# Interleaving the first sequence's tokens over its four tiles, and loading them with two transfers

## What was changed

Tile t of sequence 0 now holds tokens t, t + 4, t + 8 and so on, so partition p holds four neighbouring tokens. Their rows are adjacent in memory, and one transfer brings two tiles in pieces of 1 KB: one on each queue in place of two each. The function `in_order` gives a view of a row of 512 tokens by tile, which for sequence 0 steps over four elements (16 bytes). f1 writes XH and XL through that view, f3 reads YC through it, and a2 reads the angles through it; sequence 1 stays as it was. The stores of sequence 0 write every fourth row.

```diff
+        def in_order(b, row):
+            return row.rearrange("p (q t) -> p t q", t=QT) if b == 0 else row.rearrange("p (t q) -> p t q", t=QT)
...
-            for m in range(0, QT, 2):
-                sp.dma_start(X[:, m, :], xv[:, m, :]).then_inc(ld[f"x0{m}"], 16)
+            xq = x[0:S, :].rearrange("(p t) d -> p t d", t=QT)
+            sp.dma_start(X[:, 0:TP, :], xq[:, 0:TP, :]).then_inc(ld["x00"], 16)
...
+            oq = out[0:S, :].rearrange("(p t) d -> p t d", t=QT)
             for t in range(NT):
                 sp.wait_ge(y_ready, t + 1)
-                sp.dma_start(ov[t], Y[:, t, :]).then_inc(stored, 16)
+                rows = oq[:, t, :] if t < QT else ov[t]
+                sp.dma_start(rows, Y[:, t, :]).then_inc(stored, 16)
...
-                        mm = turn(W[:, c * P:(c + 1) * P], YC[:, c, t * P:(t + 1) * P])
+                        mm = turn(W[:, c * P:(c + 1) * P], in_order(b, YC[:, c, :])[:, t, :])
...
-            for m in range(1, QT, 2):
-                act.dma_start(X[:, m, :], xv[:, m, :]).then_inc(ld[f"x0{m}"], 16)
+            act.dma_start(X[:, TP:QT, :], xq[:, TP:QT, :]).then_inc(ld["x01"], 16)
...
-                    act.activation(XH[:], W[:, 0:S], ACT.Copy).then_inc(xqt_upper, 1)
+                    act.activation(in_order(b, XH[:]), W[:, 0:S].rearrange("p (t q) -> p t q", t=QT), ACT.Copy).then_inc(xqt_upper, 1)
...
-                    dve.wait_ge(ld[f"x0{m}"], 16)
+                    dve.wait_ge(ld[f"x0{m // TP}"], 16)
...
-                    dve.tensor_tensor(XL[:], W[:, 0:S], XH[:].bitcast(F32), ALU.subtract).then_inc(xqt_ready, 1)
+                    dve.tensor_tensor(in_order(b, XL[:]), W[:, 0:S].rearrange("p (t q) -> p t q", t=QT), in_order(b, XH[:].bitcast(F32)),
+                                      ALU.subtract).then_inc(xqt_ready, 1)
...
-                    at = item[2] * N
-                    link_all([dve.scalar_tensor_tensor(out=RC[:, k, :], in0=W[:, k * N:(k + 1) * N],
-                                                       scalar=col(("bq", "bqs")[k]), in1=K[:, o + at:o + at + N],
+                    at, tiles = item[2] * N, slice(item[2] * TP, (item[2] + 1) * TP)
+                    link_all([dve.scalar_tensor_tensor(out=RC[:, k, :].rearrange("p (t q) -> p t q", t=TP),
+                                                       in0=W[:, k * N:(k + 1) * N].rearrange("p (t q) -> p t q", t=TP),
+                                                       scalar=col(("bq", "bqs")[k]), in1=in_order(b, K[:, o:o + S])[:, tiles, :],
                                                        op0=ALU.add, op1=ALU.mult) for k, o in enumerate((K_CQ, K_SQ))])
```

More of the change, by code:

```diff
@@ L285, in mega_kernel @@
         Y = X
-        names = ["x00", "x01", "x02", "x03", "x1", "ctx", "cols", "wq", "wk", "wv", "ident", "const", "rope", "wout", "ffn", "l1", "moe"]
+        names = ["x00", "x01", "x1", "ctx", "cols", "wq", "wk", "wv", "ident", "const", "rope", "wout", "ffn", "l1", "moe"]
         ld = {n: sem(f"ld_{n}") for n in names}
@@ L817, in _ @@
         def _(act):
-            xv = x.rearrange("(t p) d -> p t d", p=P)
-            for m in range(1, QT, 2):
-                act.dma_start(X[:, m, :], xv[:, m, :]).then_inc(ld[f"x0{m}"], 16)
+            xq = x[0:S, :].rearrange("(p t) d -> p t d", t=QT)
+            act.dma_start(X[:, TP:QT, :], xq[:, TP:QT, :]).then_inc(ld["x01"], 16)
             act.dma_start(CT, ctx.rearrange("(b c) d -> c b d", b=B)).then_inc(ld["ctx"], 16)
```

## The computation

```python
x = x + tanh(g_xattn[0]) * L0_xattn(ctx, layernorm(x))   # 8 heads; queries: tokens, keys: ctx + tokens
x = x + tanh(g_ffn[0]) * L0_ffn(layernorm(x))            # quantised linear, conv over 3 tokens, silu, quantised linear
x = x + tanh(g_xattn[1]) * L1_xattn(layernorm(x), ctx)   # 16 heads, rotary angles on queries and keys
x = x + tanh(g_ffn[1]) * L1_ffn(layernorm(x))            # 8 experts, top 2, and a shared one

def L0_ffn(x):
    h = bit_linear(x, w1)                                # quantises x per token
    h = conv1d(h.T, conv_w, padding=1).T + conv_b        # along the tokens
    return bit_linear(silu(h), w2)
```

## Baseline

| | |
|---|---|
| time, median of 3 | 264.71 us (264.69 to 265.05) |
| profiled execution | 264.35 us, span 262.4 us |
| PE busy | 254.0 us, 97% |
| PEld busy | 189.2 us, 72% |
| DVE busy | 217.1 us, 83% |
| ACT busy | 192.2 us, 73% |
| chain that ended last | PE 70%, DVE 18%, ACT 5%, issue 5% |
| DMA from 2.8 to 8.0 us | 207 GB/s, engines busy 0.69 of the time |
| TensorE clock | 1.0 of full speed granted |

### Its profile

The page is one execution under the profiler, slowest core; times in us unless marked ns, Lnnn a source line. Parts: engine busy times, 40 slices in busy tenths (PEclk is TensorE's granted clock), DMA queues, the critical chain, the costliest instruction groups (busy, mean ns, idle before and its releaser), DMA issues.

```text
span 262.4 us, 5607 instructions
## 1 busy us (share of the span) xinstructions
PE 254.0 (97%) x1869; PEld 189.2 (72%) x1869; DVE 217.1 (83%) x534; ACT 192.2 (73%) x463; POOL 31.1 (12%) x53
## 2 busy tenths in 40 slices
PE   7899999999999999999999999989999999999996
PEld 3568779779779878868787788767657565575675
DVE  5599979866766698998999787889899999899861
ACT  1689887788658678697899966179998699834551
POOL 3000002000000010201100102020003110424130
PEclk9999999999999999999999999999999999999999
DMA  6293491300400004300300000000000000000001
GB/s 184 56 239 97 95 343 32 90 4 0 95 1 1 2 0 101 86 0 4 92 4 0 0 2 0 4 0 1 2 0 4 4 1 0 2 9 4 21 10 40
DMA packets 8848, 10.70 MB, mean 41 GB/s; under 512 B 1115, under 2 KB 5877, under 8 KB 8821
## 3 DMA queue, kind: packets, MB, share of 16 engines
q1 hardware_dynamic: 7792, 9.70, 13.7%
q10 hardware_dynamic: 1029, 0.65, 0.8%
HBM read 4.99 MB, written 0.52 MB: 21 GB/s over the span
## 4 chain that ended last, share of the span: by engine, by line
PE 70%; DVE 18%; ACT 5%; issue 5%; POOL 1%; DVEq 0%; ACTq 0%; POOLq 0%
PE slot L518 19%; PE slot L608 13%; PE slot L589 6%; PE slot L590 6%; PE slot L564 3%; PE slot L615 3%; DVE mx L1152 3%; PE slot L570 2%; PE slot L761 2%; PE slot L755 2%; DVE RB L1157 2%; ACT S L910 2%; PE slot L706 2%; PE slot L749 2%; PE slot L579 2%
## 5 line engine op out<-in xcount | busy, mean ns | idle before, releaser
L1046 DVE TENSOR_REDUCE nm<-slot 128x1 f32<-128x589 f32 x64 | 47.6, 766 | 9.7 <-PE slot L590 9.3
L838 ACT ACTIVATE PR<-slot,nm 128x589 f32<-128x589 f32 x64 | 47.7, 749 | 9.3 <-DVE nm L1046 8.8
L518 PE MATMUL slot<-K,PR 128*128 128x128 f32 (+1 forms) x320 | 44.3, 276 | 0.2
L589 PE MATMUL slot<-KH,Q 128*128 128x296 f32 (+1 forms) x128 | 42.1, 345 | 0.2
L518 PEld LDWEIGHTS slot<-K,PR 128*128 128x128 f32 (+1 forms) x320 | 36.1, 142 | 8.1 <-ACT PR L838 5.0
L608 PE MATMUL slot<-PT,V 128*64 128x256 f32 (+1 forms) x320 | 38.1, 384 | 0.7 <-ACT PT L773 0.7
L773 ACT ACTIVATE PT<-slot 128x640 f32<-128x640 f32 x47 | 32.2, 705 | 8.3 <-PE slot L518 7.3
L590 PE MATMUL slot<-KL,Q 128*128 128x296 f32 (+1 forms) x128 | 36.1, 299 | 0.0
L910 ACT ACTIVATE S<-slot,mx 128x77 f32<-128x77 f32 x128 | 29.2, 365 | 6.3 <-DVE mx L1152 5.6
L608 PEld LDWEIGHTS slot<-PT,V 128*64 128x64 f32 (+1 forms) x320 | 22.1, 137 | 12.3 <-issue 3.5
L589 PEld LDWEIGHTS slot<-KH,Q 128*128 128x128 f32 x128 | 24.2, 189 | 3.6 <-issue 1.4
(11 more groups left out here) (169 smaller groups left out, 478.2 us busy)
## 6 DMA issues: line engine op xcount, KB each, us to landing
KH<-KH SPq DMA_DIRECT2D x16, 147.5 KB, 2.5
KL<-KL SPq DMA_DIRECT2D x16, 147.5 KB, 2.6
CTT<-in_ctxT SPq DMA_DIRECT2D x1, 640.0 KB, 3.9
K<-in_const SPq DMA_DIRECT2D x1, 589.0 KB, 4.9
WGU<-in_wgu SPq DMA_DIRECT2D x1, 580.0 KB, 6.0
out<-X SPq DMA_DIRECT2D x8, 64.0 KB, 1.5
L1W<-in_l1w SPq DMA_DIRECT2D x1, 384.0 KB, 3.8
WD<-in_wdT SPq DMA_DIRECT2D x1, 320.0 KB, 6.5
```

Source lines behind the costliest of these rows:

```text
L518: return pe.transpose(dst, src, ident[0:p, 0:p])
L589: pe.matmul(W[:, K0 + lo:K0 + hi], q, KH[:, g % 4, lo:hi], start=True, stop=False)
L838: act.activation(PR[:, s, :], W[:, K0:K0 + KEYS0], ACT.Exp, bias=nm0[:, s:s + 1], accum_out=sum0[:, b, p * 2 + f, t, e:e + 1]).then_inc(pr ...
L1046: dve.tensor_reduce(nm0[:, s:s + 1], W[:, K0:K0 + KEYS0], AX.X, ALU.max, negate=True).then_inc(max_ready, 1)
```

## Measured

New time over old: 1.0073, so slower.

The changed kernel took 267.08 us (median of 11 runs, 266.31 to 269.02), the kernel before 265.43 us (median of 11 runs beside it, 264.67 to 266.73). The ratio is 1.0073, 95% interval 1.0053 to 1.0092: slower by about 1.9 us (1.4 to 2.4). The profiled execution had a span of 264.6 us, against 262.4.

What follows compares the result with a forecast made beforehand. The prediction took TensorE to bound the head, with VectorE about 0.25 us of slack, and its attention work to mostly hide longer later operations. Sum: 264.71 + about 0.1 = 264.8 us, range 264.3 to 265.9 us.

Steps and rivals of the forecast that it cites:

- a longer copy is mostly hidden: Feed-forward and rotary stages of the first sequence: TensorE's attention of the second hides longer operations; 0 to 0.3 us for all.
- strongest rival: First sequence's 16 stepped weight loads take twice as long, unhidden: 2.3 us, 267.0 us; half or more about one in five.
- a later first landing: Head, load of x: first landing shares the engines with 128 KB more, up to 0.44 us later, costing 0 to 0.2 us.
- VectorE's slack: Head: VectorE's context normalisation ends about 0.25 us before TensorE, after its zero matmuls, loads the context tile.
- an earlier x would gain nothing: Head: an x that came earlier would wait for TensorE, which runs zero matmuls until 7.41 us; no gain.

## Afterwards

### Why the prediction was wrong

The forecast was 264.8 us, no change, with a range of 264.3 to 265.9; the changed kernel took 267.08 us, 0.73% over the 265.43 us beside it. (Another 0.7 us of the distance is the starting point: three runs of the kernel before had given 264.71 us, the eleven beside the changed one gave 265.43.) The main cause is that ScalarE and VectorE operations with an operand in 16-byte steps grew longer and TensorE waited for them: the XH copy (f1, ScalarE) went from 597 to 1,095 ns, the XL subtraction (f1, VectorE) from 692 to 1,096 and each of four products with the rotary angles (RC, a2, VectorE) from 476 to 672. From f1 on, all later work in the trace came 0.69 us later, and from a2 on another 0.77 us. With the same two transfers but tokens interleaved over pairs of tiles, so that the steps are 8 bytes, these operations took 635, 692 and 476 ns and the kernel was as fast as before (ratio 0.9997, 0.9976 to 1.0018).

- The step that failed: "TensorE is busy with attention of the second sequence meanwhile, so a longer copy is mostly hidden", with 0 to 0.3 us for all later stages. They cost 0.69 + 0.15 + 0.77 = 1.6 us in the trace. TensorE is busy, but what it takes up next waits for steps of the attention on ScalarE and VectorE, and those engines work in a fixed order too. The longer copy stood ahead of the exp of sequence 1 in ScalarE's queue: TensorE's wait for that exp went from 0.17 to 0.54 us. The longer subtraction stood on VectorE ahead of sequence 1's query step, for the end of which TensorE now waited 0.32 us. At a2 the products stood on VectorE ahead of a residual sum (TensorE waited 0.69 us for it in place of 0.39) and of their own sum (0.57 in place of 0.19), and all of 4 x 0.2 us came through: with the angles alone read without steps the trace no longer moved there, and the kernel was 0.49% over the one before in place of 0.73%.
- The prediction named the 16-byte steps and priced them from the wrong side: its strongest rival charged the weight loads of YC with 16 x 0.141 = 2.3 us. They did grow, from 141 to about 205 ns, 16 x 0.064 = 1.0 us in all, but around f3 the trace moved by only 0.15 us. The copies and products, whose growth did reach TensorE, were taken as hidden.
- The Trainium skill, "SBUF — State Buffer", section "Door 1: The DMA port swizzle", says that SBUF has lines of 16 bytes and that two hits in a line are needed for full bandwidth. ScalarE and VectorE agree: steps of 16 bytes cost 0.8 to 1.0 ns an element, steps of 8 bytes 0 to 0.07. TensorE's weight loads of YC do not: 209 ns at the longest with 8-byte steps and 213 with 16, against 143 without.
- At the head a later first landing was foreseen and its size was off. It was put up to 0.44 us later; the statistics started at 3.56 us in place of 2.83, 0.73 later (between 3.35 and 3.50 in five other profiles with joined loads), and the forecast of 0.2 us at most behind VectorE's slack became 0.55 us in the profile. Two tiles joined in one transfer land when the second used to: in the trace before the four tiles landed at 2.80, 2.97, 3.56 and 3.72 us, after the two pairs at 3.54 and 3.72. VectorE used to work on the first tiles meanwhile.
- That 0.55 us is no fixed price: the two transfers put alone into the kernel before gave a ratio of 1.0008 (0.9989 to 1.0026, which holds 0 and 0.55 us alike). The zero matmuls ended at 7.41 us in the profile before, and between 7.73 and 9.00 us in seven others; where they end late, TensorE hides VectorE's delay. The profile before was also a short one: its span of 262.4 us lies below those of all 38 executions of that kernel timed beside the experiments (262.5 to 264.1). Three kernels with the joined loads and no 16-byte steps had mean spans only 0.1 to 0.3 us above the kernel before, so the usual price of the head lies nearer to that, and most of the measured loss belongs to the later stages.
- That an earlier x would gain nothing held in kind: with a transfer for each tile the statistics began 0.56 us earlier and the zero matmuls, which ended at 7.84 us, came last.

### What to carry to other kernels

When a layout change saves a few transfers, price the views it puts on every later operand: a 4-byte element in 16-byte steps made ScalarE and VectorE operations 1.4 to 1.8 times as long here, and the same idea with 8-byte steps left them within 6% of their length. A matmul engine that is busy 97% of the time did not hide a longer copy whose queue also feeds it: look at what stands next in that queue. Tiles that are worked on one after the other should land one after the other; a joined transfer lets its first tile be used only when its last is there (3.54 us in place of 2.80 here).

### What was not expected of the hardware

- A stepped read and a stepped write did not add up on VectorE: the XL subtraction, with both, lost (1,096 - 692) / 512 = 0.79 ns an element, and the RC product, another operation with a stepped read alone, (672 - 476) / 256 = 0.77. No run has a stepped write alone on VectorE.
- TensorE's passage to its higher level (its zero matmuls' weight loads come 0.86 us apart, then 0.43) came in eight profiles anywhere between 4.2 and 7.6 us, after the same zero matmuls since 1.45 us, which moved the end of the head by up to 1.6 us, nearly as much as the whole effect studied here.
- Larger pieces saved the DMA engines no time in sum. When the first x was loaded, the median packet of 1 KB took 46 ns and that of 512 bytes 27, but some took much longer: the 256 packets of 1 KB took 14.4 us together, the first 512 of 512 bytes 14.3. The last of the four tiles landed at 3.72 us in both kernels.
